# Three 16-head attentions: projection steps moved to other pair slots, and the repeat of the reciprocals moved from VectorE to GpSimd

### Which function is being tuned?

```
def _L0_xattn_ref(q, k, v, mask, w_q, b_q, w_k, b_k, w_v, b_v, w_o, b_o):   # q = layernorm(x), k = v = context
    qh = (q @ w_q + b_q).reshape(B, Sq, 16, 8).transpose(0, 2, 1, 3)
    kh = (k @ w_k + b_k).reshape(B, Sk, 16, 8).transpose(0, 2, 1, 3)
    vh = (v @ w_v + b_v).reshape(B, Sk, 16, 8).transpose(0, 2, 1, 3)
    scores = jnp.einsum('bhqd,bhkd->bhqk', qh, kh) * 8 ** (-0.5)
    scores = jnp.where(mask == 0, -10000.0, scores)
    attn = jax.nn.softmax(scores, axis=-1)
    out = jnp.einsum('bhqk,bhkd->bhqd', attn, vh).transpose(0, 2, 1, 3).reshape(B, Sq, 128)
    return out @ w_o + b_o
```

### What does the change do?

The copy that repeats each head's reciprocal over its eight columns leaves VectorE; GpSimd does it as an addition of zero, after its kmask of two batches later. The steps through M_BANK get other slots. In L0a and L2x: transpose of the next group's x in slot 3, its K in 4, its Q in 6, its V in slot 0 of its own group, the output of the group before in slot 2. In L0x: transpose in 3, K in 4, V in 5, Q in 6, z in slot 0 behind the transposes. ScalarE copies the divisors before the last unit of slot 1 and no longer behind it. VectorE's normalisation, addition to x and statistics move with them, and the loads of context and mask wait for their last reader.

```
--- before.py
+++ after.py
@@ -949,7 +949,7 @@
         probsT = t("probsT", [128, 2, QUADS, PER * S])
         rrep, rT, oT = t("rrep", [128, GT]), t("rT", [128, GT]), t("oT", [128, GT])
         scaled_mask = t("scaled_mask", [128, PER])
-        spare = t("spare", [128, 1])
+        spare, zero = t("spare", [128, 1]), t("zero", [128, 1])
         if masked:
 
             score_bias = t("score_bias", [128, 1 if causal else 2, 1 if causal else G, S], BF16)
@@ -970,6 +970,7 @@
             then = Chain(pool, prep_ready)
             then(nc.gpsimd.memset(vpad[:], 0.0))
             then(nc.gpsimd.memset(spare[:], 0.0))
+            then(nc.gpsimd.memset(zero[:], 0.0))
 
             then(nc.gpsimd.memset(scaled_mask[:], scale))
             for j in range(QUADS):
@@ -985,12 +986,15 @@
                                              fill=MASKED, base=0, pattern=[[-1, S]], channel_multiplier=1))
 
         norm = Norm(p, ctx, name)
-        prepared = 11 + 2 * causal
+        prepared = 12 + 2 * causal
 
 
         FIRST_STEPS = (2, 3, 0, 1, 4) if cross else (0, 1, 2, 3, 4)
 
-        RUNNING_STEPS = (0, 2, 1, 3)
+
+
+        STEP_IN = {3: 0, 4: 2, 5: 3, 6: 1} if where_mask else {3: 0, 4: 2, 6: 1}
+        LATE_STEP = 4 if where_mask else 3
 
         front_banks = lambda first: (M_BANK, S_BANK[0], S_BANK[1]) if first else (M_BANK, M_BANK, M_BANK)
         PAIRS = U // 2
@@ -1004,19 +1008,21 @@
             if cross:
                 @block.sync
                 def _(sp):
-                    def load(g):
+                    def load(g, waits):
+                        if waits:
+                            sp.wait_ge(*(s_psum if where_mask else v_psum).at(g - 1, 1))
                         sp.dma_start(ctxT[:], ins["ctx_T"][:, ds(g * GT, GT)]).then_inc(ctx_in.sem, 16)
                         if key_mask:
+                            if waits:
+                                sp.wait_ge(*s_psum.at(g - 1, 1))
                             sp.dma_start(mask_q[:], ins["key_mask"].rearrange("(a b) k -> a b k", a=1)[:, ds(g * G, G), :]
                                          .to_broadcast([128, G, S])).then_inc(mask_in.sem, 16)
                         if where_mask:
                             sp.dma_start(mask_q[:].rearrange("p b k -> p (b k)"), ins["mask_qk"][:, ds(g * GT, GT)]).then_inc(mask_in.sem, 16)
                             sp.dma_start(mask_k[:], ins["mask_kq"][:, ds(g * GT, GT)]).then_inc(mask_in.sem, 16)
-                    load(0)
+                    load(0, False)
                     with sp.Fori(1, NG) as g:
-
-                        sp.wait_ge(*s_psum.at(g - 1, 1))
-                        load(g)
+                        load(g, True)
 
             @block.gpsimd
             def _(pool):
@@ -1045,6 +1051,14 @@
                         .then_inc(extra_ready.sem, 1)
                     pool.wait_ge(*extra_ready.at(g, b + 1))
                     nc.gpsimd.tensor_tensor(rsum[:, b, :], rsum[:, b, :], extra[:], ALU.add).then_inc(sum_ready.sem, 1)
+
+                def repeated(g, a, b):
+
+
+                    pool.wait_ge(*r_steps.at(g, b + 1))
+                    nc.gpsimd.tensor_tensor(rrep[:, batch(b)].rearrange("p (h d) -> p h d", h=H),
+                                            rrec[:, b, :].unsqueeze(2).to_broadcast([128, H, HD]),
+                                            zero[:].unsqueeze(2).to_broadcast([128, H, HD]), ALU.add).then_inc(r_ready.sem, 1)
 
                 def batches(g, a, steps, first, last):
                     if first:
@@ -1061,6 +1075,8 @@
                                                     ALU.mult).then_inc(kmask_ready.sem, 1)
                         if where_mask and not (first and b < 2):
                             masked_terms(*before(g, a, b, 2, G), first)
+                        if not (first and b < 2):
+                            repeated(*before(g, a, b, 2, G))
                         if b == 2 and not last:
                             masks(g + 1, 1 - a)
                 prepare(pool)
@@ -1128,7 +1144,7 @@
                     if step == 1:
                         pe.wait_ge(*xnT_ready.at(g, 1))
                         if not first:
-                            pe.wait_ge(*k_ready.at(g, 1))
+                            pe.wait_ge(*(v_ready if where_mask else k_ready).at(g, 1))
                         mm(q_bank[:], lhsT=w[w_q][:], rhs=xnT[:], start=True, stop=True).then_inc(q_psum.sem, 1)
                     if step == 2:
                         if cross:
@@ -1138,7 +1154,7 @@
                         mm(k_bank[:], lhsT=w[w_k][:], rhs=ctxT[:], start=True, stop=True).then_inc(k_psum.sem, 1)
                     if step == 3:
                         if not first:
-                            pe.wait_ge(*q_ready.at(g, 1))
+                            pe.wait_ge(*(k_ready if where_mask else q_ready).at(g, 1))
                         for b in range(G):
                             last = mm(v_bank[:, batch(b)], lhsT=ctxT[:, batch(b)], rhs=w[w_v][:], start=True, stop=True)
                         last.then_inc(v_psum.sem, 1)
@@ -1172,22 +1188,21 @@
                     if first:
                         for step in FIRST_STEPS:
                             front(g, a, step, True)
-                    for k in range(steps or 4):
+                    for k in range(steps or 3):
                         if steps:
                             scores(g, a, k, first)
-                        if k == 0 and where_mask and steps and not first:
-                            front(g, a, 4)
-                        if k == 3 and not first:
-                            outputs(g - 1)
                         if (steps or k < 1) and not (first and k < 1):
                             h, ha, hk = before(g, a, k, 1, PAIRS)
                             transposes(h, ha, 2 * hk, first)
                             transposes(h, ha, 2 * hk + 1, first)
-                        if not last:
-                            if k == 4:
+                        if k == 0 and steps and not first:
+                            front(g, a, LATE_STEP)
+                        if k == 2 and not first:
+                            outputs(g - 1)
+                        if not last and k in STEP_IN:
+                            if k == 3:
                                 pe.wait_ge(*((z_ready if where_mask else v_ready).at(g, 1) if first else x_done.at(g - 1, 1)))
-                            if k >= 4:
-                                front(g + 1, 1 - a, RUNNING_STEPS[k - 4])
+                            front(g + 1, 1 - a, STEP_IN[k])
                         if k % 2 == 1 and not (first and k < 3) and (steps or k == 1):
                             h, ha, hk = before(g, a, k, 3, PAIRS)
                             values(h, ha, hk // 2, first)
@@ -1212,9 +1227,17 @@
                         start(g, a)
                         if where_mask:
                             masked_values(g, a)
-                    for k in range(steps or 2):
-                        for u in (2 * k, 2 * k + 1) if steps else ():
+                    def divisors(g):
+                        act.wait_ge(*rT_psum.at(g, 1))
+                        nc.scalar.activation(rT[:], M_BANK[:], ACT.Copy).then_inc(rT_ready.sem, 1)
+
+                    if not steps:
+                        divisors(g - 1)
+                    for k in range(steps):
+                        for u in (2 * k, 2 * k + 1):
                             b, j = u // 4, u % 4
+                            if u == 3 and not first:
+                                divisors(g - 1)
                             act.wait_ge(*max_ready.at(g, u + 1))
                             if not (first and u < 4):
                                 act.wait_ge(*t_psum.at(g, u - 3))
@@ -1226,12 +1249,9 @@
                             if where_mask and j == 3:
                                 act.wait_ge(*e_in.at(g, b + 1))
                                 nc.scalar.activation(e[:, b, :], eshift[:, b, :], ACT.Exp).then_inc(e_ready.sem, 1)
-                        if k == 0 and where_mask and steps and not first:
+                        if k == 0 and where_mask and not first:
                             masked_values(g, a)
-                        if k == 1 and not first:
-                            act.wait_ge(*rT_psum.at(g - 1, 1))
-                            nc.scalar.activation(rT[:], M_BANK[:], ACT.Copy).then_inc(rT_ready.sem, 1)
-                        if k == 4 and not last:
+                        if k == 3 and not last:
                             start(g + 1, 1 - a)
                 norm.scalar(act)
                 all_groups(act, pairs, PAIRS)
@@ -1268,9 +1288,6 @@
                     if where_mask:
                         dve.wait_ge(*sum_ready.at(g, b + 1))
                     v.reciprocal(rrec[:, b, :], rsum[:, b, :]).then_inc(r_steps.sem, 1)
-                    dve.wait_ge(*r_steps.at(g, b + 1))
```

(20 more changed lines are left out.)

### What did one profiled run look like?

The page is one execution under the profiler, slowest core; times in us unless marked ns, Lnnn a source line. Parts: engine busy times, 40 slices in busy tenths (PEclk is TensorE's granted clock), DMA queues, the critical chain, the costliest instruction groups (busy, mean ns, idle before and its releaser), DMA issues. The chain is left out here.

```text
span 2777.6 us, 58678 instructions
## 1 busy us (share of the span) xinstructions
PE 2225.6 (80%) x16936; PEld 1417.4 (51%) x16940; DVE 2088.1 (75%) x6540; ACT 1560.3 (56%) x6701; POOL 807.5 (29%) x1100
## 2 busy tenths in 40 slices
PE   5999899989998974396508888998868888899845
PEld 2555455557775553296504444555435554466624
DVE  6888799988886767654636667888878888577677
ACT  4777566653333431053207996777447776566557
POOL 2111323300000001775676652111345554000022
PEclk9999899999998975598859998999889999999977
DMA  6300100000000013186411000000000000000000
GB/s 201 140 1 1 35 14 22 23 1 1 0 1 1 0 57 134 52 275 194 152 48 39 1 1 24 17 16 8 1 1 2 2 1 1 31 16 15 1 8 23
DMA packets 58492, 108.45 MB, mean 39 GB/s; under 512 B 11728, under 2 KB 15376, under 8 KB 58000
## 3 DMA queue, kind: packets, MB, share of 16 engines
q1 hardware_dynamic: 40848, 72.28, 7.7%
q0 software_dynamic: 8192, 16.79, 2.1%
q10 hardware_dynamic: 9216, 16.78, 1.6%
HBM read 61.77 MB, written 44.04 MB: 38 GB/s over the span
## 5 line engine op out<-in xcount | busy, mean ns | idle before, releaser
L741 ACT ACTIVATE L3a_probs<-L3a_scored,L3a_nmax 128x128 f32<-128x128 f32 x512 | 198.9, 389 | 78.0 <-POOL L3a_nmax L566 74.0
L1223 ACT ACTIVATE L0x_probs<-bank,L0x_nmax 128x128 f32<-128x128 f32 x512 | 180.1, 377 | 85.3 <-DVE L0x_nmax L1251 84.5
L1223 ACT ACTIVATE L0a_probs<-bank,L0a_nmax 128x128 f32<-128x128 f32 x512 | 180.1, 378 | 62.3 <-DVE L0a_nmax L1257 58.0
L1223 ACT ACTIVATE L2x_probs<-bank,L2x_nmax 128x128 f32<-128x128 f32 x512 | 180.2, 377 | 58.2 <-DVE L2x_nmax L1257 55.8
L2624 ACT ACTIVATE L2a_probs<-bank,L2a_nmax 128x128 f32<-128x128 f32 x512 | 180.0, 424 | 23.9 <-DVE L2a_nmax L2667 18.4
L612 PE MATMUL bank<-L3a_kmask,L3a_qT 128*128 128x512 f32 x256 | 138.1, 622 | 18.7 <-POOL L3a_kmask L584 18.5
L2541 POOL TENSOR_TENSOR L2a_vmask<-L2a_v,L2a_temperature 128x512 f32<-128x512 f32 x128 | 131.0, 1047 | 70.4 <-PE bank L2558 63.6
L2930 ACT ACTIVATE L3x_probs<-bank,L3x_nmax 128x128 f32<-128x128 f32 x256 | 91.8, 390 | 98.7 <-DVE L3x_nmax L2973 98.7
L1840 POOL DMA_INDIRECT slot_x<-L1f_xn_all,L1f_rows x128 | 124.0, 969 | 79.0 <-DVE L1f_rows L2056 40.4
L1545 ACT ACTIVATE L0f_relu<-bank 128x512 f32<-128x512 f32 x128 | 75.7, 597 | 120.5 <-PE bank L1499 120.5
L1850 POOL DMA_INDIRECT L1f_got<-slot_y,L1f_rows x128 | 123.1, 962 | 68.2 <-issue 37.5
(11 more groups left out here) (681 smaller groups left out, 6300.7 us busy)
## 6 DMA issues: line engine op xcount, KB each, us to landing
slot_x<-zeros SPq DMA_DIRECT2D x64, 256.0 KB, 3.5
L1f_x_in<-slot_x SPq DMA_DIRECT2D x64, 256.0 KB, 3.7
slot_y<-L1f_y ACTq DMA_DIRECT2D x64, 256.0 KB, 2.9
L1f_keys_w<-L_ffn_keys SPq DMA_DIRECT2D x8, 512.0 KB, 9.6
L1f_values_w<-L_ffn_values SPq DMA_DIRECT2D x8, 512.0 KB, 10.4
x_res<-x SPq DMA_DIRECT2D x4, 512.0 KB, 5.9
w_L_ffn_W<-L_ffn_W SPq DMA_DIRECT2D x2, 1024.0 KB, 6.0
L0x_ctxT<-ctx_T SPq DMA_DIRECT2D x8, 256.0 KB, 2.7
```

The costliest lines, as they stand in the source:

```text
L741: done = nc.scalar.activation(probs[:, u % 4, batch(c)], src[:, batch(c)], ACT.Exp, bias=nmax[:, b, h:h + 1], accum_out=rsum[:, b, h:h + 1])
L1223: done = nc.scalar.activation(probs[:, u % 4, batch(c)], S_BANK[j][:, batch(c)], ACT.Exp, bias=nmax[:, b, h:h + 1], accum_out=rsum[:, b, h ...
```

### How long did it take before?

| | |
|---|---|
| median of three executions | 2772.98 us |
| the profiled execution | 2779.28 us |
| its span | 2777.6 us |
| TensorE busy | 2225.6 us (80%) |
| VectorE busy | 2088.1 us (75%) |
| ScalarE busy | 1560.3 us (56%) |
| GpSimd busy | 807.5 us (29%) |
| exponentials of L0a, L0x, L2x (ScalarE, 512 each) | 180.1, 180.1, 180.2 us |
| granted TensorE clock over the span | 0.905 |

### What did the forecast say?

TensorE and VectorE together were taken to set the pace, with time lost to uneven slots. Eight groups of 1.5 + 0.7 + 0.7 us make 23 us: 2773 - 23 = 2750 us, range 2724 to 2778 us.

### Did it help?

New time over old: 1.0043, so close to no change.

The changed kernel took 2789.14 us (median of nine executions, 2782.51 to 2793.65), beside 2776.80 us for nine of the kernel before on the same chip: a ratio of 1.0043, 95% interval 1.003 to 1.0056. The prediction was 2750 us, faster.

What follows compares the result with a forecast made beforehand.

Steps and rivals of the forecast that it cites:

- The repeat on GpSimd: L0x: four copies of 438 ns per group leave VectorE, 1.75 of 37.2 us; GpSimd's additions expected off the path.
- The evening-out: K, V (L0x: K alone) and output leave the slots with values; slots come nearer to the mean, 3.9 us in L0a.
- strongest way to the other side: Slots 2 and 3: TensorE waits for VectorE, 1 us per group net in 24 groups, about 2797 us; slower 0.16.
- its sum: All three stages: eight groups of 1.5 us (L0x), 0.7 (L0a) and 0.7 (L2x) make 23 us, giving 2750 us.
- the largest gain in L0x: L0x, where VectorE is fullest: 1.5 us per group come back, mostly from the copies.

### Why was the prediction wrong?

**The main cause.** The change put each of two links between VectorE and TensorE into a single slot: division by VectorE and output by TensorE (slot 2), addition to x by VectorE and transposes of the next x by TensorE (slot 3). The second is a link only through M_BANK: the transposes do not need the sum, they need the bank that the addition still reads. Before, a slot's distance lay in each link, and the two waits came to 0.9 us. VectorE came to the division and to the addition only behind the two row maxima of the slot, so TensorE, which goes in order, stood for them: 10.0 and 11.4 us in L0x, 5.0 and 6.1 in L0a, 4.6 and 6.2 in L2x, 43.3 us together. With the same slots, the same TensorE list and the same work on GpSimd, but division and addition ahead of the row maxima, the kernel took 2736.45 us: 53 us below the changed kernel and 1.35% below the kernel before (ratio 0.9865, 0.9838 to 0.9892). That run shows the cause: of the 43.3 us of waits 4.0 were left.

**The repeat on GpSimd was judged rightly in direction.** The prediction took the four copies per group off VectorE as a gain, mostly in L0x, and GpSimd's additions as off the path. The change of the repeat alone, with all slots as before, took 2765.41 us, a ratio of 0.9967. In the middle groups it gave 0.9 us per group in L0x and 0.5 in L0a; the prediction had 1.5 us per group in L0x for both parts of the change, mostly from the copies. The addition takes GpSimd 0.40 us, the copy that it replaces took VectorE 0.23 us undisturbed. The Trainium skill, "GPSIMD Engine Reference", section "4.1 Engine selection", advises VectorE for elementwise work since GpSimd is slower at it; by these two durations, of unlike instructions, the trace agrees; by the kernel's time the move paid here, where GpSimd had the room.

**The evening-out was real, and the step from it to the time failed.** The prediction argued that uneven slots are what is lost, and that slots nearer to the mean give it back. Slots 4 to 7 did: together 2.4 us less per group in L0a and 4.6 in L0x, and TensorE's waits for ScalarE's probabilities fell by 27.5 us over the three stages. But the sum credited the slots that lost a step and did not ask of the slots that received one when its input, or its bank, is ready: it put the waits for VectorE at nothing, and they measured 43.3 us. Slots 2 and 3 grew by 2.9 us in L0a and by 4.4 us in L0x; with division and addition ahead of the row maxima they grow by 0.6 and 1.6 us, and the rest is gone. With the repeat left on VectorE, the new slots alone made the kernel 1.22% slower (2809.16 us); over half of what L0x lost there, 17.7 of 30.7 us, was TensorE's busy time at a lower granted clock (0.89 for 0.96).

**The danger was named and then priced as unlikely.** The prediction's strongest way to the other side was just this, TensorE standing for VectorE at the output and at the transposes. It priced that at 2797 us, near the 2789.14 us measured, but kept it out of its sum and gave slower a chance of 0.16. The wait at the output could have been priced from the trace of the kernel before. Its slot 2 of L0a, VectorE:

```profile
172.10 1.29 DVE L1257 TENSOR_REDUCE L0a_nmax<-bank 128x4 f32<-128x512 f32 x2 [1.42 <-PE bank L1094]
173.30 0.68 DVE L1317 TENSOR_TENSOR L0a_oT<-bank,L0a_rT 128x512 f32<-128x512 f32 x1
```

and TensorE in the same slot:

```profile
172.00 1.09 PE L1102 MATMUL bank<-ident,L0a_probs 128*128 128x128 f32 x8
172.93 0.59 PE L1090 MATMUL bank<-L0a_score_bias,ident_bf 128*128 128x512 bf16 x2
```

TensorE is through with the transposes of slot 2 at about 173 and goes on to the next slot; the divided output is there at 173.98. By these rows an output placed behind those transposes waits about 1.0 us, an estimate, and the changed kernel measured 5.0 us of idle TensorE in seven groups, 0.7 us each. Two waits of this kind in each group stood against a gain that the sum put at 0.7 us per group in L0a and L2x.

**L0x waited most, where the slots carry most on VectorE.** Each of its row maxima is followed by a minimum with the floor (0.23 us or more), the pair by a shift, and the normalisation of the next x (1.47 us in the group shown) stands ahead of slot 3. So the addition is ready later, and TensorE waits 1.90 us for it in L0x (1.02 us in L0a). With the addition ahead of the row maxima it starts as the normalisation ends, and 0.67 us of the wait is left in L0x, none in L0a. The prediction expected the largest gain in L0x because VectorE is fullest there; the same fullness makes a link through VectorE long. No run took apart which of these instructions costs how much.

**Waits move.** With the division alone ahead of the row maxima, L0x lost its wait of 10.0 us at the output and won only 2.7 us: TensorE came sooner to the addition, and that wait grew from 11.4 to 17.0 us, with the clock at 0.54 of full speed behind it. Its six middle groups even took 3.6 us longer. The two links had to be moved together.

**Where the rest of the gain came from.** The run with both links ahead gains more than the 39.3 us of waits that it removes. In the three stages TensorE's idle time fell by 38.9 us and its busy time, for the same list, by 10.4 us, 8.5 of them in L0x, where the granted clock was 0.96 in the changed kernel and 0.99 in that run. The two make the 49.3 us by which the stages got shorter.

**What stays open.** With both links ahead, slot 1 of L0x still takes 5.79 us (4.71 before). The sums over masked values (z) now pass through the shared bank just ahead of it, and ScalarE's copies stand in a new order; no run took that apart. Division and addition ahead of the row maxima were not tried in the old slots. Nor was a bank of its own for the output, which by the reading above should free the transposes from the addition.

### What carries over to other kernels?

When steps of one chain are dealt out to slots, go through the chain link by link: when is the input ready on the engine that makes it, and when does the in-order engine that needs it come by. A bank that is read before it is written again is such a link too. A slot of distance between maker and taker was worth more here than even slots, and where there is none, the maker can do that link first, ahead of work that can wait. A change that empties one engine and leaves the time as it was or worse, as here, is a reason to look for such a chain.

### What did the hardware show besides?

**A short stand was followed by a lower clock.** In L0x of the changed kernel TensorE stood for 1.90 us in slot 3 and was granted 0.95 of full speed in that stretch and 0.55 in the next:

```profile
430.00:433.90 3.90, 2.03 (x12) 1.03 (x12) 3.79 (x10) 1.56 (x9) 3.75 (x5) 0.95 0.00 0
433.90:437.20 3.30, 3.27 (x39) 2.73 (x40) 1.88 (x6) 1.94 (x10) 0.96 (x1) 0.55 0.00 0
...
396.80:399.00 2.20, 2.18 (x39) 1.73 (x40) 1.86 (x6) 1.93 (x10) 0.95 (x1) 1.00 0.00 0
```

The same work in another group, behind the same wait (last row), ran at full speed, 2.2 us for 3.3. Of the six middle groups two were hit (slot 3 of 7.77 and 7.95 us, 6.60 by the median); with the wait of 2.8 us in the run with the division alone ahead, slot 3 was long in all six. The Trainium skill, "TensorE: Matmul & The Clock Gate", section "What's actually happening", says that a gate sets the clock to 1.2 or 2.4 GHz by how busy the engine has been; these rows agree.

**Some VectorE instructions stand for GpSimd.** The minimum behind a row maximum, on 128x4 elements, mostly takes 0.23 us. Here it began while GpSimd made kmask and ended with it, after 0.92 us; between 380 and 500 us all ten minima that began under a kmask ended 0.02 to 0.03 us before it. VectorE and GpSimd in the changed kernel:

```profile
384.00 0.92 DVE L1271 TENSOR_SCALAR L0x_nmax<-L0x_rowmax,L0x_nfloor 128x4 f32<-128x4 f32 x1
```

```profile
383.86 1.04 POOL L1072 TENSOR_TENSOR L0x_kmask<-L0x_kT,L0x_scaled_mask 128x512 f32<-128x512 f32 x1
```

So what the repeat took off VectorE was partly waiting for GpSimd (442 ns in the mean, 0.23 us undisturbed). Such waits depend on where the instructions fall: the minima of L0x took 36.0 us before, 34.2 us with the repeat moved alone, and 42.1 us with the new slots as well. The Trainium skill, "GPSIMD Engine Reference", section "1. Specifications", says that GpSimd shares its interfaces to on-chip memory with VectorE, in contention with some of VectorE's instructions; the two rows agree.
